# A transformer block on one core: row maxima of four heads turned by one transpose and sent through device memory, GpSimd's fills set later, and a new order of work

### Which function is being tuned?

```python
# x: (32, 512, 256); 16 heads of 16; blocks of 128 rows; block 0 is global
x = x + layernorm(attention(layernorm(x)))
x = x + layernorm(ffn(layernorm(x)))        # relu(x @ W1 + b1) @ W2 + b2, 256 -> 1024 -> 256

def attention(x):
    q, k, v = split(x @ w_qkv.T + b_qkv)    # per head: (512, 16)
    # a query block sees its own block and block 0; block 0 sees all
    attn = softmax(q * hd**-0.5 @ k.T + mask)
    return (attn @ v) @ w_out.T + b_out
```

### What was edited?

One transpose turns the 128 x 16 maxima of a quad into 16 x 128. Since the shift rows need 2 x 2 rows of 512, the 16 rows are stored to a tensor in device memory (two buffers, by the parity of the quad) and loaded from there into the rows of both pairs at once. `neg_max` has its axes in another order, and the waits change with the transfers. GpSimd sets the ones of `stack` and `values` after the first sequence's two reciprocal roots. All five lists of `ORDER` are new; of them only TensorE's part from `max_t` of quad 0 to its scores is shown, and SyncE's list.

```diff
 ORDER = {
     "PE": [
-        ("scores", 17, -1), ("scores", 18, -1), ("scores_max", 5, 0), ("max_t", 0, 0), ("f2", 3, -2),
-        ("scores", 19, -1), ("o_t", 2, -1), ("scores_max", 6, 0), ("scores_max", 7, 0), ("scores_max", 8, 0),
-        ("pv", 3, -1), ("v", 0, 0), ("v", 1, 0), ("x1", 0, 1), ("scores", 0, 0), ("scores_max", 9, 0),
...
+        ("scores", 17, 0), ("scores", 18, 0), ("scores_max", 7, 1), ("max_t", 0, 1), ("f2", 2, -1),
+        ("o_t", 2, 0), ("scores", 19, 0), ("scores_max", 8, 1), ("scores_max", 9, 1), ("o2", 0, 0),
+        ("f2", 3, -1), ("pv", 3, 0), ("scores", 0, 1), ("scores", 1, 1), ("scores_max", 10, 1), ("o_t", 3, 0),
...
     "SP": [
-        ("load_stack", 0, 18), ("load_stack", 1, 18), ("load_row", 2, 17), ("load_stack", 2, 18),
-        ("store", 1, 15), ("load_row", 3, 17), ("load_stack", 3, 18), ("load_stack", 4, 18),
-        ("load_row", 0, 18), ("load_stack", 5, 18), ("store", 0, 16), ("load_stack", 6, 18), ("load_xa", 0, 20),
-        ("load_xr", 0, 17), ("load_row", 1, 18), ("load_stack", 7, 18),
+        ("store", 1, 10), ("load_stack", 3, 13), ("store_row", 3, 12), ("load_row", 3, 12),
+        ("load_stack", 4, 13), ("store_row", 0, 13), ("load_xr", 0, 12), ("load_row", 0, 13),
+        ("load_stack", 5, 13), ("load_stack", 6, 13), ("load_stack", 7, 13), ("store_row", 1, 13),
+        ("load_xa", 0, 15), ("store", 0, 11), ("load_row", 1, 13), ("load_stack", 0, 14), ("store_row", 2, 13),
+        ("load_stack", 1, 14), ("load_row", 2, 13), ("load_stack", 2, 14),
...
-        neg_max = sb("neg_max", [P, 2, KB, 2, 2])
-        max_t = sb("max_t", [4, L], F32R)
+        neg_max = sb("neg_max", [P, 2, 2, 2, KB])
+        max_t = sb("max_t", [4 * KB, P], F32R)
+        shift = nc.dram_tensor("shift_rows", [2, 4 * KB, P], F32, kind="Internal").ap()
...
+                elif what == "store_row":
...
+                    wait(sp, ev["max_t"], b, QUADS, n + 1)
...
+                    sp.dma_start(shift[n % 2], max_t[:, :].bitcast(F32)).then_inc(row_out, 16)
                 elif what == "load_row":
-                    wait(sp, ev["max_t"], b, QUADS, n + 1)
-                    for pair in range(2):
-                        sp.dma_start(stack[STACK:STACK + ROW + 1:ROW, 0, 2 * n + pair, :].bitcast(F32),
-                                     max_t[2 * pair:2 * pair + 2, :].bitcast(F32)).then_inc(row_in, 16)
+                    at = slice(STACK, STACK + ROW + 1, ROW)
+                    wait(sp, row_out, b, 16 * QUADS, 16 * (n + 1))
+                    sp.dma_start(stack[at, 0, 2 * n:2 * n + 2, :].bitcast(F32),
+                                 shift[n % 2].rearrange("(s j k) n -> j s (k n)", s=2, j=2)).then_inc(row_in[n % 2], 16)
...
                 if what == "max_t":
                     wait(pe, red_done, b, QC, CH * (n + 1))
-                    for kb in range(KB):
-                        last = nc.tensor.transpose(dst[0:4, kb * P:(kb + 1) * P],
-                                                   neg_max[:, n % 2, kb, :, :].rearrange("p s j -> p (s j)"),
-                                                   ident[:, :])
+                    last = nc.tensor.transpose(dst[0:4 * KB, 0:P],
+                                               neg_max[:, n % 2, :, :, :].rearrange("p s j k -> p (s j k)"),
+                                               ident[:, :])
...
-                    nc.vector.tensor_copy(max_t[:, :], bank("max_t", n)[0:4, :]).then_inc(ev["max_t"], 1)
+                    nc.vector.tensor_copy(max_t[:, :], bank("max_t", n)[0:4 * KB, 0:P]).then_inc(ev["max_t"], 1)
...
-            for j in range(2):
-                nc.gpsimd.memset(stack[ROW * j + 32:ROW * (j + 1), 1, :, :].bitcast(F32), 1.0).then_inc(ones_set, 1)
-                pool.wait_ge(ones_set, j + 1)
-            nc.gpsimd.memset(values[:, :, :], 1.0).then_inc(consts, 1)
-            pool.wait_ge(consts, 2)
+            def set_ones():
+                pool.wait_ge(rstd_done["ln1"], 2)
...
+                    if kind == "ln1" and n == 1 and isinstance(b, int) and b == 0:
+                        set_ones()
```

More of the change, by code:

```diff
@@ L18 @@
     "PE": [
-        ("f2", 2, -2), ("scores_max", 4, 0), ("scores", 15, -1), ("scores", 16, -1), ("pv", 2, -1),
-        ("scores", 17, -1), ("scores", 18, -1), ("scores_max", 5, 0), ("max_t", 0, 0), ("f2", 3, -2),
-        ("scores", 19, -1), ("o_t", 2, -1), ("scores_max", 6, 0), ("scores_max", 7, 0), ("scores_max", 8, 0),
-        ("pv", 3, -1), ("v", 0, 0), ("v", 1, 0), ("x1", 0, 1), ("scores", 0, 0), ("scores_max", 9, 0),
-        ("scores", 1, 0), ("o_t", 3, -1), ("x1", 1, 1), ("scores", 2, 0), ("o2", 1, -1), ("qk", 0, 1),
@@ L24 @@
[L24 to L33, removed]
+        ("scores_max", 2, 1), ("scores_max", 3, 1), ("scores", 13, 0), ("o_t", 1, 0), ("f2", 1, -1),
@@ new lines @@
+        ("f1", 4, -1), ("f1", 5, -1), ("scores_max", 4, 1), ("scores", 14, 0), ("scores_max", 5, 1),
+        ("f1", 6, -1), ("f1", 7, -1), ("scores", 15, 0), ("scores_max", 6, 1), ("scores", 16, 0), ("pv", 2, 0),
+        ("scores", 17, 0), ("scores", 18, 0), ("scores_max", 7, 1), ("max_t", 0, 1), ("f2", 2, -1),
+        ("o_t", 2, 0), ("scores", 19, 0), ("scores_max", 8, 1), ("scores_max", 9, 1), ("o2", 0, 0),
+        ("f2", 3, -1), ("pv", 3, 0), ("scores", 0, 1), ("scores", 1, 1), ("scores_max", 10, 1), ("o_t", 3, 0),
[3 rows of a table added]
@@ new lines @@
+        ("scores", 5, 1), ("qk", 2, 2), ("scores", 6, 1), ("pv", 0, 1), ("scores", 7, 1), ("max_t", 2, 1),
+        ("o_t", 0, 1), ("qk", 3, 2), ("scores", 8, 1), ("scores_max", 15, 1), ("x2", 0, 0), ("x2", 1, 0),
+        ("scores", 9, 1), ("scores_max", 16, 1), ("scores_max", 17, 1), ("scores_max", 18, 1), ("f1", 0, 0),
+        ("f1", 1, 0), ("f1", 2, 0), ("f1", 3, 0), ("scores_max", 19, 1), ("scores", 10, 1),
+        ("scores_max", 0, 2), ("pv", 1, 1), ("scores", 11, 1), ("scores", 12, 1), ("scores_max", 1, 2),
@@ L34 @@
+        ("f2", 0, 0), ("max_t", 3, 1),
     ],
     "ACT": [
[L36 to L44, removed]
+        ("lnf_apply", 1, -2), ("x1_hi", 0, 1), ("exp", 2, 0), ("x1_hi", 1, 1), ("exp", 3, 0), ("exp", 4, 0),
+        ("qk_hi", 0, 1), ("qk_hi", 1, 1), ("lny_apply", 0, -1), ("exp", 5, 0), ("lny_apply", 1, -1),
@@ new lines @@
+        ("qk_hi", 2, 1), ("exp", 6, 0), ("read_o", 0, 0), ("x1_keep", 0, -1), ("exp", 7, 0), ("x1_keep", 1, -1),
+        ("qk_hi", 3, 1), ("exp", 8, 0), ("x2_hi", 0, -1), ("x2_hi", 1, -1), ("exp", 9, 0), ("relu", 0, -1),
+        ("relu", 1, -1), ("relu", 2, -1), ("relu", 3, -1), ("exp", 10, 0), ("read_o", 1, 0), ("exp", 11, 0),
+        ("exp", 12, 0), ("exp", 13, 0), ("relu", 4, -1), ("relu", 5, -1), ("exp", 14, 0), ("relu", 6, -1),
+        ("relu", 7, -1), ("exp", 15, 0), ("exp", 16, 0), ("read_o", 2, 0), ("exp", 17, 0), ("exp", 18, 0),
@@ L45 @@
+        ("exp", 19, 0), ("o2_hi", 0, 0), ("read_o", 3, 0), ("lnf_apply", 0, -1), ("exp", 0, 1), ("exp", 1, 1),
+        ("o2_hi", 1, 0),
     ],
     "DVE": [
[L47 to L60, removed]
+        ("reduce", 8, -2), ("ln1_mean", 1, -1), ("f2_out", 3, -4), ("lnf_shift", 0, -4), ("reduce", 9, -2),
@@ new lines @@
+        ("lnf_stats", 1, -4), ("ln1_apply", 0, -1), ("lnf_mean", 1, -4), ("ln1_apply", 1, -1),
+        ("normal_o", 3, -3), ("reduce", 10, -2), ("v_out", 0, -2), ("v_out", 1, -2), ("lnf_shift", 1, -4),
+        ("o2_lo", 1, -3), ("reduce", 11, -2), ("x1_lo", 0, -1), ("op_out", 0, -3), ("copy_max", 1, -2),
+        ("lny_stats", 0, -3), ("x1_lo", 1, -1), ("lny_mean", 0, -3), ("op_out", 1, -3), ("reduce", 12, -2),
+        ("lny_stats", 1, -3), ("lny_shift", 0, -3), ("lny_mean", 1, -3), ("qk_lo", 0, -1), ("reduce", 13, -2),
@@ new lines @@
+        ("qk_lo", 1, -1), ("lny_shift", 1, -3), ("reduce", 14, -2), ("ln2_stats", 0, -3), ("qk_lo", 2, -1),
+        ("ln2_mean", 0, -3), ("ln2_stats", 1, -3), ("copy_max", 2, -2), ("ln2_mean", 1, -3),
+        ("ln2_apply", 0, -3), ("normal_o", 0, -2), ("ln2_apply", 1, -3), ("qk_lo", 3, -1), ("reduce", 15, -2),
+        ("x2_lo", 0, -3), ("x2_lo", 1, -3), ("reduce", 16, -2), ("reduce", 17, -2), ("reduce", 18, -2),
+        ("ln1_stats", 0, 0), ("reduce", 19, -2), ("reduce", 0, -1), ("reduce", 1, -1), ("f2_out", 0, -3),
@@ L61 @@
+        ("copy_max", 3, -2), ("reduce", 2, -1), ("normal_o", 1, -2), ("f2_out", 1, -3), ("reduce", 3, -1),
+        ("lnf_stats", 0, -3), ("reduce", 4, -1), ("reduce", 5, -1), ("reduce", 6, -1), ("ln1_mean", 0, 0),
+        ("copy_max", 0, -1), ("lnf_mean", 0, -3), ("reduce", 7, -1), ("ln1_stats", 1, 0), ("f2_out", 2, -3),
+        ("normal_o", 2, -2), ("o2_lo", 0, -2),
     ],
     "POOL": [
-        ("lny_rstd", 1, 9), ("x1_add", 0, 9), ("x1_add", 1, 9), ("final_add", 1, 8), ("ln2_rstd", 0, 9),
@@ L64 @@
-        ("ln2_rstd", 1, 9), ("h_lo", 0, 9), ("h_lo", 1, 9), ("ln1_rstd", 0, 12), ("h_lo", 2, 9), ("h_lo", 3, 9),
-        ("h_lo", 4, 9), ("h_lo", 5, 9), ("h_lo", 6, 9), ("h_lo", 7, 9), ("ln1_rstd", 1, 12), ("lnf_rstd", 0, 9),
```

(48 more changed lines are left out.)

### Where does the old version spend its time?

The page is one execution under the profiler, slowest core; times in us unless marked ns, Lnnn a source line. Parts: engine busy times, 40 slices in busy tenths (PEclk is TensorE's granted clock), DMA queues, the critical chain, the costliest instruction groups (busy, mean ns, idle before and its releaser), DMA issues.

```text
span 2265.8 us, 50967 instructions
## 1 busy us (share of the span) xinstructions
PE 2116.1 (93%) x18432; PEld 1648.0 (73%) x18432; DVE 1567.3 (69%) x3140; ACT 1418.0 (63%) x2437; POOL 764.4 (34%) x1161
## 2 busy tenths in 40 slices
PE   4899999999999999999999999999999999999985
PEld 2577777777777777777777777777777777777765
DVE  5767786667776677776667776677776667776542
ACT  2567666566666666666666666666666666666563
POOL 2033333233233233233233233243233233233234
PEclk8999999999999999999999999999999999999998
DMA  5332343332333323333323333322333323332300
GB/s 132 84 59 64 78 85 69 68 59 62 80 78 70 72 54 69 81 79 71 73 53 69 82 79 70 74 55 67 83 79 70 75 53 70 82 79 61 65 22 20
DMA packets 128931, 158.35 MB, mean 70 GB/s; under 512 B 27617, under 2 KB 78561, under 8 KB 128737
## 3 DMA queue, kind: packets, MB, share of 16 engines
q1 hardware_dynamic: 128208, 155.24, 32.0%
q10 hardware_dynamic: 528, 0.52, 0.1%
HBM read 37.17 MB, written 16.78 MB: 24 GB/s over the span
## 4 chain that ended last, share of the span: by engine, by line
PE 56%; DVE 15%; issue 10%; ACT 8%; POOL 6%; SPq 1%; DMA 1%; DVEq 0%; POOLq 0%; ACTq 0%
PE p_lin L341 17%; PE p_lin L445 14%; PE p_att L326 6%; POOL h_lo L678 5%; PE p_lin L377 5%; DVE neg_max L554 4%; PE p_lin L373 4%; PE p_att L323 4%; PE p_lin L334 3%; PE p_lin L386 2%; ACT h_hi L503 2%; ACT h_f L503 2%; DVE qk L569 2%; PE p_lin L403 2%; DVE x_lo L565 2%
## 5 line engine op out<-in xcount | busy, mean ns | idle before, releaser
L554 DVE TENSOR_REDUCE neg_max<-p_att 128x4 f32<-128x1024 f32 (+1 forms) x640 | 765.5, 1212 | 237.3 <-PE p_att L323 162.6
L472 ACT ACTIVATE probs<-p_att 128x1024 f32<-128x1024 f32 x640 | 635.7, 1027 | 253.6 <-PE p_att L326 158.0
L678 POOL TENSOR_TENSOR h_lo<-h_f,h_hi 128x256 fp32r<-128x256 f32 x512 | 365.1, 737 | 584.6 <-ACT h_hi L503 581.5
L503 ACT ACTIVATE h_f<-p_lin,b_s 128x256 f32<-128x256 f32 x512 | 249.2, 487 | 264.4 <-PE p_lin L341 264.4
L341 PE MATMUL p_lin<-x_hi,w_hi 128*128 128x256 f32 (+1 forms) x1280 | 304.6, 319 | 35.8 <-DVE x_lo L565 19.2
L326 PE MATMUL p_att<-stack 49*128 49x256 f32 (+1 forms) x3072 | 311.8, 304 | 9.6 <-DVE neg_max L554 8.2
L326 PEld LDWEIGHTS p_att<-stack 49*128 49x128 f32 (+1 forms) x3072 | 237.5, 187 | 94.7 <-issue 54.5
L445 PE MATMUL p_lin<-w_hi,h_hi 128*128 128x256 f32 x1024 | 293.0, 286 | 3.4 <-ACT h_hi L503 3.3
L445 PE MATMUL p_lin<-w_lo,h_hi 128*128 128x256 f32 x1024 | 284.1, 277 | 0.0
L445 PE MATMUL p_lin<-w_hi,h_lo 128*128 128x256 f32 x1024 | 283.8, 277 | 0.0
L341 PE MATMUL p_lin<-x_lo,w_hi 128*128 128x256 f32 (+1 forms) x1280 | 283.5, 303 | 0.0
(11 more groups left out here) (77 smaller groups left out, 3196.1 us busy)
## 6 DMA issues: line engine op xcount, KB each, us to landing
stack<-qk SPq DMA_DIRECT2D x1536, 64.0 KB, 2.3
xr<-x SPq DMA_DIRECT2D x32, 512.0 KB, 4.9
out<-yf SPq DMA_DIRECT2D x64, 256.0 KB, 2.5
xa<-x SPq DMA_DIRECT2D x31, 512.0 KB, 3.9
stack<-max_t SPq DMA_DIRECT2D x256, 4.0 KB
probs<-w SPq DMA_DIRECT2D x2, 512.0 KB, 4.8
probs<-w_qkv_t SPq DMA_DIRECT2D x2, 384.0 KB, 5.4
xa<-x ACTq DMA_DIRECT2D x1, 512.0 KB, 4.7
```

Of the source, the lines that this page charges most:

```text
L472: nc.scalar.activation(probs[:, prob_slot(quad, c), :, :], bank("scores", n)[:, :, :], ACT.Exp, scale=SCALE).then_inc(exp_done, 1)
L503: last = nc.scalar.activation(dst, bank("f1", n)[:, u * HALF:(u + 1) * HALF], ACT.Relu, bias=b1_s[:, m:m + 1])
L554: nc.vector.tensor_reduce(dst, src, axis=AX.X, op=ALU.max, negate=True).then_inc(red_done, 1)
L678: last = nc.gpsimd.tensor_tensor(h_parts[1][:, m, :], h_f[:, n % 2, u, :], h_parts[0][:, m, :].bitcast(F32), ALU.subtract)
```

### How long did it take before?

| | |
|---|---|
| device time, median of three | 2275.53 us (2271.7 to 2275.71) |
| the profiled execution's own time | 2267.57 us |
| its span | 2265.8 us |
| TensorE matmul busy | 2116.1 us (93%) |
| VectorE, ScalarE, GpSimd busy | 1567.3, 1418.0, 764.4 us |
| turning the maxima, line 386: matmuls, median of one | 512, 272 ns |
| copying them, line 558: copies, median of one | 128, 669 ns |
| issue to landing, `stack<-qk` and `out<-yf` | 2.3 and 2.5 us |
| TensorE's longest waits in total | line 334 for `xr` of VectorE, 33.0 us in 32 waits; line 341 for `x_lo` of VectorE, 19.2 us in 33 |

### What was expected?

TensorE was taken to bound the whole middle of the run, busy 769.6 of 800 us. From 2275.5 us, 42 us for the transposes and 2 us for the start were subtracted: about 2231 us, between 2196 and 2262 us.

### What happened to the run time?

Faster: a run takes 2.7% less time than it did.

The kernel takes 2212.11 us (median) where the one before takes 2273.61 us beside it: ratio 0.9728, 95% interval 0.9708 to 0.9748, 61.5 us less. One of its four executions took 3254.94 us at a mean granted clock of 0.556; the ratio leaves it out, and without it the median is 2211.24 us. The profiled execution took 2212.98 us, its span is 2211.2 us, 54.6 us less than the span before, which belongs to an execution of 2267.57 us, shorter than all four that stand beside the change.

The account below looks back on a forecast made before the run.

Parts of the forecast that it names:

- The transposes, 128 x 0.33 = 42 us: TensorE, turning each quad's maxima: three of four transposes go, saving some 0.33 us for each of 128 quads, 42 us.
- The longer way of the shift rows: Maxima to scores: two transfers replace one, about 2.3 to 2.5 us more; eight other jobs in between taken as enough.
- VectorE's shorter copy: VectorE's copy of the maxima: shrinks by less than 0.67 us x 128, but off the path.
- The new order at zero: The engines' new order of work: put at zero, with a spread; TensorE's idle time there is 30 us in 800.
- The start, 2 us earlier: Kernel start: with GpSimd's fills behind the first layernorm's reciprocal roots, TensorE's first transposes start some 2 us earlier, once.
- The rival: Each quad's scores wait 0.7 us for shift rows or VectorE's order: 90 us, ending near 2321 us; slower given 0.09.

### Why the forecast time held, and which of its steps did not

The forecast was 2231 us, 2196 to 2262 us, faster; measured were 2212.1 us. The sign and the range held, the sum behind them only in part. That the sum came within 20 us is partly luck: the transposes brought 9 us less than was reckoned and the start went the other way, while the new order (18.6 us) and what the new path gave beyond the transposes (some 10 us) stood in it at zero.

**The main cause.** TensorE, the engine that sets the time, has less work with the maxima, in an order in which most of this shows in the time. Against 2274.1 us before, the change is 62 us faster. The maxima's new path (one transpose, a copy of 16x128, a store and a load) makes 43.4 us of that in the new order: with the old path put back the kernel took 2255.5 us. Most of it, 33.1 us, is TensorE's three transposes: with only these put back the kernel took 2245.2 us, and TensorE's busy time rose by 31.8 us. The new order with the late fills gives the other 18.6 us. What the path is worth depends on the order: in the old one, the path alone made the kernel no faster, 2279.9 us against 2274.1 us. With one stack load moved in SyncE's list the old order took 2253.3 us with the new path and 2264.4 us with the old one, so there the path was worth 11.1 us.

**The transposes, 128 x 0.33 = 42 us, all on the engine that sets the time.** The mechanism was right in the new order, the size was off: 33.1 us, 0.26 us a quad. The 0.33 us themselves are there: with four transposes the matmul behind them started 0.36 us after the first, with one 0.04 us after it. What failed is that all of it stays saved. At one quad in four the transposes of the attention's output `o_t` come next; with one transpose of the maxima TensorE waits there for ScalarE's `o_t`, 11.1 us in 32 waits, and with four this wait is 0.8 us in one. The 33.1 us are not the transposes alone, either: with four the scores also wait 19.0 us for the shift rows, 2.2 us with one.

**The longer way of the shift rows, for which eight jobs between the transpose and the first scores were taken as enough.** For the scores this held, they wait 2.2 us in all, and the added store landed 1.4 us after its issue, not 2.3 to 2.5 us. But I looked for the cost only at the scores. In the old order it came through SyncE's queue: a load that waits for its store to land holds up the stack loads behind it, ScalarE may not overwrite their source, VectorE empties the bank late, and TensorE's next transposes start up to 1.8 us late (15.7 us in 23 waits from 300 to 1900 us, 3.4 us before), and behind the one that was followed up the granted clock was 0.54 for 3.4 us. Moving one stack load ahead of that pair in SyncE's list brought the kernel from 2279.9 to 2253.3 us. That move takes 9.5 us off the kernel with the old path as well, so it isn't the path's cost alone. In the new order other jobs stand between most stores and their loads, and SyncE's waits for the store sum to 62.8 us (73 times) in place of 161.8 us (128 times).

**VectorE's shorter copy, taken to be off the path.** In the order before, TensorE's list of waits does not have it. In the new order with the old copy of 4x512 TensorE waits for it 49 times, 19.5 us in all, and 0.7 us with the copy of 16x128, so there the copy is on TensorE's path. What that is worth in time was not shown.

**The new order at zero.** It was worth 18.6 us with the old path. In its trace TensorE's wait once a sequence for `xr`, 33.0 us in 32 waits before, is down to 12.0 us in two; in exchange it waits once a sequence for ScalarE's `probs`, 19.6 us in 32, at matmuls where that was 1.4 us in three. In all TensorE is idle 140.8 us in place of 149.7 us, and the same 18432 matmuls keep it busy 2105.4 us in place of 2116.1 us. Which of the moved jobs carry this was not tried, and the order was not tried without the late fills.

**The start, 2 us earlier.** It went the other way. The reciprocal roots did come earlier, at 7.45 us for the second in place of 10.42 us. But GpSimd's fill of the stack now started beside the last two of VectorE's four applications of the layernorm, and each of these two took as long as the fill beside it, 3.68 us where 0.41 us is the median. TensorE's first transposes started at 15.67 us, not 12.09 us. With the fills held until VectorE was done, they started at 9.06 us and the kernel took 2205.1 us, 7.0 us less: GpSimd's early roots were worth 3.0 us at the start, and the fill beside VectorE cost more than that. In the kernel before the fills ran beside VectorE's statistics, and these kept their pace (0.75 us for two). The Trainium skill, in "SBUF — State Buffer", section "Who interferes with whom", says that VectorE and GpSimd share one pair of SBUF ports, that `tensor_scalar` can take it in a two-port mode, and that whoever comes second is blocked for the whole instruction. The trace agrees on the length: VectorE's two took 3.68 us each beside fills of 3.50 and 3.54 us. Which came first it does not settle, as the starts lie 0.02 us apart, the first time VectorE's ahead (8.25 and 8.27 us).

**The rival, named as the strongest way to slower.** It had the scores of each quad wait 0.7 us for their shift rows or for VectorE, and the kernel end at 2321 us. In the new order it didn't come about, but it was near: with four transposes put back the scores waited for shift rows 29 times, 19.0 us. In the old order the longer way of the rows did make the kernel slower, by another route and only by 5.7 us.

What stays open: some 10 us of the path's 43.4 us are beyond the transposes, and the traces do not show where. The kernel with the old path took 2255.4 to 2258.0 us in three executions, at mean granted clocks of 0.978 and 0.979; the one that was traced took 2248.1 us, at 0.981, and that is only 2.1 us more than the traced one with four transposes put back. The waits for VectorE's longer copy could hold the 10 us, or the clock of the executions that were not traced; the copy was not changed alone.

### What carries over to other kernels?

Work taken off the busiest engine is worth its time only where that engine does not run into a wait for another engine right behind it, or into one for something that the change made later; measure the part alone, and also in the order that it replaces. In SyncE's list a load that waited for its store to land held up the loads behind it, and one job moved out from behind it was worth 26.5 us (9.5 us of it also without the store): put other jobs between such a pair, and nothing that another engine needs soon behind it. A fill moved off one path can stall another engine, here VectorE for some 6.5 us: look at what runs beside its new place.

### What was not expected of the hardware?

- A GpSimd fill (3.50 us) held a VectorE `tensor_scalar` for 3.68 us, where 0.41 us is usual; `bn_stats` beside such a fill kept its 0.4 us, and a `tensor_tensor` with two SBUF inputs (the low part of the weights) took 1.75 us beside one, as it did in the kernel before with no fill running. For the last case the Trainium skill, in "SBUF — State Buffer", section "Who interferes with whom", says that a VectorE instruction with two SBUF inputs contends with a GpSimd instruction that reads SBUF and not with one that only writes it; the trace agrees, with 1.75 us either way.
- With the new path in the old order, one gap of 1.41 us on TensorE ahead of the transposes at 1018.00 us, amid a few shorter ones, was followed by a granted clock of 0.54 from 1021.0 to 1024.4 us. With one stack load moved in SyncE's list that wait was gone, and the granted clock from 200 to 2050 us was 1.00 in place of 0.99.
- A store of 8 KB to device memory landed 1.4 us after its issue (median of 128), 3.5 us at the most.
